# One-hot comparison as one tensor_tensor per table, and products stored per block

### What does this kernel compute?

```python
e = jnp.stack([tbl_0[ids[:, 0]], ..., tbl_25[ids[:, 25]]], axis=1)       # (2048, 26, 128)
all_emb = jnp.concatenate([r_bottom_output[:, None, :], e], axis=1)     # (2048, 27, 128)
gram = jnp.einsum('bfd,bgd->bfg', all_emb, all_emb)
z = gram[:, _TRIU_I, _TRIU_J]                                           # 351 pairs
h = jnp.concatenate([z, r_bottom_output], axis=1)                       # 479 columns
h = jnp.maximum(h @ W_top1 + b_top1, 0.0)                               # 512
h = jnp.maximum(h @ W_top2 + b_top2, 0.0)                               # 256
y = h @ W_top3
```

### Which lines change?

Each table's comparison becomes a single tensor_tensor over all 8 chunks, with the ids and the chunk numbers, both in SBUF, as broadcast inputs. `gram` holds a whole block, is stored once a block, and its copy waits for the stores of the block before. To make room, the ids buffer holds four tables in place of five: the fifth's ids are loaded later, into the place of the first's, and the ids of the first four come in one load, placed behind the next block's first tile. The ids for the first comparisons share the memory of `staged`.

```diff
-        ids32 = sb("ids32", [P, SIDE * NB2], I32)
-        ids_pre = sb("ids_pre", [P, SIDE * NB], I32)
+        ids32 = sb("ids32", [P, (SIDE - 1) * NB2], I32)
         staged = sb("staged", [P, SIDE, TB, P])
+        ids_pre = staged[:, :, :, :].rearrange("p f t n -> p (f t n)").bitcast(I32)
-        gram = sb("gram", [P, TWO, Q])
+        gram = sb("gram", [P, TWO, QB])
+        gram_last = gram[:, :, :].rearrange("p g q -> p (g q)").rearrange("p (t g q) -> p t g q", t=TB, g=TWO)
...
+                if not isinstance(b, int) or b:
+                    wait(sp, onehot_done, PRE + SIDE * b)
+                cols = slice(0, (SIDE - 1) * NB2)
+                sp.dma_start(ids32[:, cols], idx_cols[b][:, cols].to_broadcast((P, (SIDE - 1) * NB2)))                  .then_inc(ids_in[0], 16)
+
+            def load_late_ids(b):
+
+                sp.wait_ge(onehot_done, PRE + SIDE * b + 1)
+                sp.dma_start(ids32[:, 0:NB2], idx_cols[b][:, (SIDE - 1) * NB2:].to_broadcast((P, NB2)))                  .then_inc(ids_in[1], 16)
...
             def block(b):
-                store_tile(b - 1, 1)
+                store_block(b - 1)
+                load_late_ids(b)
                 load_block(b - 1)
+                load_tile(b + 1, 0)
                 load_ids(b + 1)
-                load_tile(b + 1, 0)
-                store_tile(b, 0)
                 load_tile(b + 1, 1)
...
             def compare(onehot_of, ids_of):
 
-                for c in range(VC):
-                    last = dve.tensor_scalar(onehot_of[:, c, :], ids_of, const[0:VP, P + c:P + c + 1], None, ALU.is_equal)
-                last.then_inc(onehot_done, 1)
+                n = onehot_of.shape[2]
+                dve.tensor_tensor(onehot_of, ids_of.rearrange("p (o n) -> p o n", o=1).to_broadcast((VP, VC, n)),
+                                  const[0:VP, P:P + VC].rearrange("p (c o) -> p c o", o=1).to_broadcast((VP, VC, n)),
+                                  ALU.is_equal).then_inc(onehot_done, 1)
...
-            def gram_copy(T):
-
-                wait(dve, gram_stored, STORES * T)
+            def gram_copy(T, t, gram_of):
+
+                if t == 0:
+                    wait(dve, gram_stored, STORES // 2 * T)
```

More of the change, by code:

```diff
@@ L99 @@
           ("pick", 1): (7,), ("pick", 2): (8,), ("pick", 3): (9,), ("pick", 4): ()}
-IDS = slice(0, 3 * NB2), slice(3 * NB2, SIDE * NB2)
-IDS_USED = 3, SIDE
 LAST_STEPS = STEPS[:STEPS.index(("dense", 1)) + 1] + [
@@ L221, in tower @@
         pre_in = sem("pre_in")
-        ids_in = [sem(f"ids_in{h}") for h in range(len(IDS))]
+        ids_in = [sem(f"ids_in{h}") for h in range(2)]
         gathered = [[sem(f"gathered{t}_{k}") for k in range(len(ROWS[t]))] for t in range(TB)]
@@ L252, in load_last_pairs @@
         def load_last_pairs(eng, loads, loaded):
-            eng.wait_ge(gram_stored, STORES * TILES)
+            eng.wait_ge(gram_stored, STORES * RUNS)
             for c, s in loads:
@@ L275, in load_tile, with store_gram @@
                 sp.dma_start(rows[t][:, 0, :], bottom[T]).then_inc(bottom_in[t], 16)
-            def store_gram(T, scratch_of):
-                sp.wait_ge(unit_out, UNITS * (T + 1))
+            def store_gram(tiles, gram_of, scratch_of):
+                sp.wait_ge(unit_out, UNITS * tiles)
                 for s in range(S):
@@ L282, in store_gram, with load_pairs @@
                     own = slice(s // 2 * 64 + at, s // 2 * 64 + at + NF)
[L283 to L288, removed]
+                    sp.dma_start(scratch_of[s, 0:NF, 0:NF, :], gram_of[own, at:at + NF, :]).then_inc(gram_stored, 16)
+                    sp.dma_start(scratch_of[s, 0:NF, NF:GW, :], gram_of[own, at:at + K, :]).then_inc(gram_stored, 16)
+            def load_pairs(stores, pairs_of, scratch_of, bottoms, loaded):
+                sp.wait_ge(gram_stored, STORES * stores)
                 wait(sp, bot_done, bottoms)
@@ L292, in load_pairs, with store_block @@
                         sp.dma_start(pairs_of(c, s), pair_rows_of(scratch_of, c, s)).then_inc(loaded[c], 16)
-            def store_tile(b, t):
-                store_gram(TB * b + t, scratch[b][:, :, :, t * Q:(t + 1) * Q])
+            def store_block(b):
+                store_gram(TB * (b + 1), gram, scratch[b])
             def load_block(b):
-                load_pairs(TB * (b + 1), lambda c, s: pairs[:, c, s, :], scratch[b], b + 1, pairs_in)
+                load_pairs(b + 1, lambda c, s: pairs[:, c, s, :], scratch[b], b + 1, pairs_in)
             def load_raw(n):
@@ L319, in _ @@
                 sp.dma_start(dst[:], src).then_inc(weights_in, 16)
+            load_late_ids(0)
             load_ids(1)
             load_tile(1, 0)
-            store_tile(0, 0)
             load_tile(1, 1)
             def block(b):
-                store_tile(b - 1, 1)
+                store_block(b - 1)
+                load_late_ids(b)
                 load_block(b - 1)
+                load_tile(b + 1, 0)
                 load_ids(b + 1)
-                load_tile(b + 1, 0)
-                store_tile(b, 0)
                 load_tile(b + 1, 1)
@@ L334, in _ @@
                 block(i)
-            store_tile(BLOCKS - 2, 1)
+            store_block(BLOCKS - 2)
+            load_late_ids(BLOCKS - 1)
             load_block(BLOCKS - 2)
             for t in range(TB):
-                store_gram(TB * (BLOCKS - 1) + t, scratch_last[t])
+                store_gram(TB * (BLOCKS - 1) + t + 1, gram_last[:, t, :, :], scratch_last[t])
                 if t == 0:
-                    load_pairs(TILES - 1, lambda c, s: pairs_last[0][:, c, s, :], scratch_last[0], 0, last_pairs_in[0])
+                    load_pairs(BLOCKS, lambda c, s: pairs_last[0][:, c, s, :], scratch_last[0], 0, last_pairs_in[0])
             load_last_pairs(sp, SP_LOADS, last_pairs_in[1])
@@ L649, in onehots @@
             def onehots(b, odd, g, n):
-                dve.wait_ge(ids_in[0 if g < IDS_USED[0] else 1], 16 * (b + 1))
+                dve.wait_ge(ids_in[g // (SIDE - 1)], 16 * (b + 1))
                 if g >= HOT:
@@ L657, in onehots @@
                     dve.wait_ge(group_done, group(b - 1, ("pick", SIDE + g - HOT)) + 1)
-                compare(hot(odd, g)[:, :, 0:n], ids32[0:VP, g * NB2:g * NB2 + n])
-            def gram_copy(T):
-                wait(dve, gram_stored, STORES * T)
+                compare(hot(odd, g)[:, :, 0:n], ids32[0:VP, g % (SIDE - 1) * NB2:g % (SIDE - 1) * NB2 + n])
+            def gram_copy(T, t, gram_of):
+                if t == 0:
+                    wait(dve, gram_stored, STORES // 2 * T)
                 for u in range(UNITS):
                     dve.wait_ge(unit_done, UNITS * T + u + 1)
-                    dve.tensor_copy(gram[:, :, u * UQ:(u + 1) * UQ],
-                                    gram_ps[:, u % 2, 0:UQ * TWO].rearrange("p (q g) -> p g q", g=TWO))\
-                       .then_inc(unit_out, 1)
+                    dve.tensor_copy(gram_of[:, :, u * UQ:(u + 1) * UQ],
+                                    gram_ps[:, u % 2, 0:UQ * TWO].rearrange("p (q g) -> p g q", g=TWO))                       .then_inc(unit_out, 1)
             def cut_low(n):
@@ L673, in cut_low, with block_steps @@
                    .then_inc(part_lo, 1)
-            def block_steps(b, odd, n=NB2):
+            def block_steps(b, odd, last_tile=gram[:, :, 0:Q], n=NB2):
                 for g in range(HOT):
                     onehots(b, odd, g, n)
-                gram_copy(2 * b - 1)
+                gram_copy(2 * b - 1, 1, gram[:, :, Q:QB])
                 for g in range(HOT, SIDE):
                     onehots(b, odd, g, n)
-                gram_copy(2 * b)
+                gram_copy(2 * b, 0, last_tile)
             for u in range(2):
@@ L693, in _ @@
                     cut_low(n)
-            gram_copy(0)
+            gram_copy(0, 0, gram[:, :, 0:Q])
             with dve.Fori(1, BLOCKS // 2) as i:
@@ L697, in _ @@
                 block_steps(2 * i, 0)
-            block_steps(BLOCKS - 1, 1, NB)
-            gram_copy(TILES - 1)
+            block_steps(BLOCKS - 1, 1, gram_last[:, 0, :, :], NB)
+            gram_copy(TILES - 1, 1, gram_last[:, 1, :, :])
 def kernel(**inputs):
```

### What does the profiler show before the change?

One profiled execution on the slowest core, in us unless ns is written; L12 is line 12 of the kernel. 1 busy time (PEld: TensorE's weight loads), 2 busy tenths in 40 slices (PEclk: granted clock), 3 DMA queues, 4 the chain that ended last, 5 costly groups with the idle time before them and its releaser, 6 DMA issues.

```text
span 398.2 us, 9618 instructions
## 1 busy us (share of the span) xinstructions
PE 350.9 (88%) x3508; PEld 295.0 (74%) x3508; DVE 188.9 (47%) x428; ACT 169.4 (43%) x313; POOL 273.2 (69%) x264
## 2 busy tenths in 40 slices
PE   0648987899999996799999997799999999989977
PEld 0646766768877785687978885688878887988856
DVE  3589938471726362263725453254634643632200
ACT  1355626442463317233275317243174415733322
POOL 5778826787777777777577777777377777777020
PEclk9996998999999999799999999699999999999997
DMA  7966854435725374253835374253745375444120
GB/s 189 300 182 184 209 177 72 98 82 145 169 70 100 91 212 86 58 107 76 222 77 102 80 216 92 58 109 79 194 85 105 74 209 106 95 94 126 31 72 6
DMA packets 93137, 48.17 MB, mean 121 GB/s; under 512 B 82548, under 2 KB 84985, under 8 KB 93096
## 3 DMA queue, kind: packets, MB, share of 16 engines
q1 hardware_dynamic: 84758, 30.70, 33.2%
q0 software_dynamic: 8320, 16.86, 16.1%
q10 hardware_dynamic: 18, 0.01, 0.0%
HBM read 38.67 MB, written 8.86 MB: 119 GB/s over the span
## 4 chain that ended last, share of the span: by engine, by line
PE 51%; POOL 20%; issue 11%; DMA 9%; SPq 5%; ACT 3%; DVE 1%; ACTq 0%; POOLq 0%
PE turn_ps L398 24%; POOL rows L368 20%; PE gram_ps L433 10%; PE mlp_ps L465 6%; DMA work<-tbl 5%; PE turn_ps L391 5%; PE mlp_ps L476 4%; SPq L292 2%; DMA rows<-tbl,idx 2%; PE mlp_ps L451 2%; DMA scratch_last<-gram 1%; SPq L256 1%; ACT feat L534 1%; ACT parts L612 1%; SPq L283 1%
## 5 line engine op out<-in xcount | busy, mean ns | idle before, releaser
L368 POOL DMA_INDIRECT rows<-tbl,idx x256 | 270.5, 1057 | 98.2 <-issue 74.4
L398 PE MATMUL turn_ps<-onehot,parts 125*128 125x512 f32 (+1 forms) x720 | 162.9, 382 | 7.1 <-issue 3.5
L398 PEld LDWEIGHTS turn_ps<-onehot,parts 125*128 125x128 f32 x720 | 126.0, 195 | 32.0 <-issue 7.0
L639 DVE TENSOR_SCALAR onehot<-ids,const 125x512 fp32r<-125x512 int32 (+1 forms) x320 | 127.1, 471 | 33.4 <-PE turn_ps L398 33.4
L665 DVE COPY gram<-gram_ps 128x432 f32<-128x432 f32 x64 | 38.8, 607 | 143.2 <-PE gram_ps L433 128.9
L534 ACT ACTIVATE feat<-turn_ps 128x512 f32<-128x512 f32 (+3 forms) x88 | 76.6, 932 | 47.8 <-PE turn_ps L391 47.3
L433 PEld LDWEIGHTS gram_ps<-feat 128*54 128x54 f32 x2048 | 58.7, 138 | 25.2 <-issue 22.0
L433 PE MATMUL gram_ps<-feat 128*54 128x54 f32 x2048 | 63.4, 223 | 15.8 <-issue 7.4
L554 ACT ACTIVATE feat<-turn_ps 128x128 f32<-128x128 f32 x80 | 26.3, 439 | 82.8 <-PE turn_ps L398 80.1
L391 PE MATMUL turn_ps<-const,rows 128*128 128x128 f32 x272 | 43.2, 285 | 19.1 <-DMA rows<-tbl,idx 18.8
L391 PEld LDWEIGHTS turn_ps<-const,rows 128*128 128x128 f32 x272 | 32.7, 145 | 26.5 <-issue 17.2
(11 more groups left out here) (17 smaller groups left out, 63.7 us busy)
## 6 DMA issues: line engine op xcount, KB each, us to landing
ids<-idx_cols SPq DMA_DIRECT2D x8, 768.0 KB
scratch<-gram SPq DMA_DIRECT2D x56, 91.1 KB
work<-tbl SPq DMA_DIRECT2D x10, 448.0 KB
rows<-tbl,idx POOLq DMA_INDIRECT x256, 3.0
ids<-idx_cols SPq DMA_DIRECT2D x8, 512.0 KB
scratch<-gram SPq DMA_DIRECT2D x56, 43.9 KB
pairs<-scratch SPq DMA_DIRECT2D x84, 29.2 KB
rows<-bottom SPq DMA_DIRECT2D x16, 64.0 KB
```

The lines of the kernel that those rows point to most:

```text
L368: pool.indirect_dma_start(rows[t][:, j, :], None, tables[TABLE_AT[j - 1]], bass.IndirectOffsetOnAxis(ap=idx[t][:, j - 1:j], axis=0)).then_ ...
L398: last = pe.matmul(bank, parts[:, x, m, c, :], moving[:, c, :], start=(c == 0 and m == 0), stop=(c == VC - 1 and m == SPLIT - 1))
L639: last = dve.tensor_scalar(onehot_of[:, c, :], ids_of, const[0:VP, P + c:P + c + 1], None, ALU.is_equal)
```

### How long did it take before?

| | |
|---|---|
| time, median of 3 | 401.96 us (399.36 to 404.42) |
| the profiled execution: its own time, and its span | 399.98 us, 398.2 us |
| granted TensorE clock, mean | 0.961 |
| busy share of TensorE matmul / VectorE / ScalarE / GpSimd | 88% / 47% / 43% / 69% |
| the chain that ended last | PE 51%, POOL 20%, issue 11%, DMA 9%, SP's queue 5%, ACT 3% |

### Faster or slower?

The kernel now needs 21.9% more time.

The changed kernel takes 488.06 us (487.46 to 490.69, 10 executions) against 401.20 us (397.92 to 404.42, 10 executions) before: a ratio of 1.219, 95% interval 1.215 to 1.223, so 22% slower.

The account below looks back on a forecast made before the run. TensorE bound the kernel, with GpSimd's gathers a near second bound. Gather losses up 110 us, partly absorbed by 20 us of waits, move the end about 90 us, less 1 or 2 us from stores: 490 us, range 430 to 530.

Parts of the forecast that it names:

- the prediction's rival: A comparison with broadcast operands doesn't hold GpSimd up, gathers all take 0.94 us, kernel ends at about 394 us; faster, 0.08.
- GpSimd as a near second bound: Per block, 32 gathers take GpSimd 43 us against TensorE's 44 us; its 20 us of waits at gates absorb some loss.
- The length of the single comparison: On VectorE, one tensor_tensor over 4096 elements a partition takes up to 4.9 us, taken as 4.5, against 3.26 us before.
- What the length alone costs: The longer comparison on VectorE by itself delays the picks by about 1 us a block.
- What GpSimd loses: Gathers lose some 3.7 us to each of 35 full comparisons, half to short ones: about 140 us in place of 29.
- The displacement of the last gather: The last gather on GpSimd moves by about 90 us, and the kernel's end with it.
- The row at 353.27 us: In the timeline before the change, the prediction took the last gather to be at 353 us.
- The 29 us that the gathers lost before: Before the change, gathers lost about 0.34 us each under the small tensor_scalars, 29 us in all (270.5 less 256 x 0.944).
- the rest of the change: Fewer, longer stores and the dropped store wait give back 1 or 2 us.

### Why was the prediction right?

**The main cause.** The kernel became 22% slower (401.2 to 488.1 us) because a tensor_tensor with both inputs in SBUF holds up a GpSimd gather that starts inside it until it is through: in place of 0.94 us the held gather takes 4.03 us in 21 cases, and up to 5.17 us. During VectorE's 4.42 us instructions GpSimd issues one gather in place of three or four. The 256 gathers took 376.0 us of GpSimd in place of 270.5 us, and the last one came 87.3 us later, with the end 85.7 us later. With the single tensor_tensor a table as the only change to the old kernel the time was 485.4 us; with the eight tensor_scalars put back into the new one it was 407.3 us. With one instruction of 4.48 us that reads one input from SBUF (an accumulating tensor_scalar against one chunk number of the eight, which leaves out part of the comparison) the gathers took 0.956 us each in place of 1.469 us, and the kernel 419.8 us, 1.034 of the old kernel beside it. So the prediction's rival, that the comparison leaves GpSimd alone and the kernel ends at 394 us, is refuted.

The Trainium skill has a reason in "SBUF — State Buffer", section "Who interferes with whom": a VectorE instruction with two SBUF inputs contends with a GpSimd instruction that reads SBUF, because the second input comes through the read interface that both share. The trace agrees: gathers of 4.03 us beside such an instruction, 0.94 us beside the accumulating one with a single input. The same section of the Trainium skill reports a probe in which a tensor_tensor did not stall a DMA, and infers that writing the descriptors needs only the write interface; the indirect gathers here were stalled, and the measurement decides. That the indices are what the gather reads there is inferred, not measured, and no run tells the second SBUF input from the tensor_tensor as such.

**GpSimd as a near second bound.** The forecast was that GpSimd, with 43 us of gathers a block against TensorE's 44 us, had next to no slack. It held: GpSimd went from 20% of the critical chain to 39%, and only 18 us of the longer gathers were absorbed by waits that it had before (98.2 us of idle time before gathers, then 80.0 us, of which some 74 us are the 0.30 us between one gather and the next). The forecast was 20 us.

**The length of the single comparison.** Forecast 4.5 us, measured 4.42 us, where the eight tensor_scalars took 3.26 us. In "VectorE: DVE Perf Modes", section "Why `tensor_tensor` can't do 2×_2P or 4×", the Trainium skill says that a tensor_tensor needs the second read port for its second tensor, so it can't use both ports to read one tensor twice as fast. In agreement with that, here it ran at 1.04 ns an element ((4423 - 2287) / 2048), the tensor_scalars at 0.80 ns with their fixed cost (3260 / 4096).

**What the length alone costs.** The forecast for the longer comparison, apart from GpSimd, was about 1 us a block. With the one-input instruction of the same length the kernel was at 1.034 of the old one, against 1.019 with the tensor_scalars put back: 1.4%, some 6 us over 8 blocks. This is rough: the intervals (1.027 to 1.041, 1.013 to 1.026) nearly touch, and the one-input kernel also had shorter gathers. In its trace TensorE's picks waited for VectorE 8 times, 8.2 us in all.

**What GpSimd loses.** Forecast 140 us in all, in place of 29, as one gather for each of 35 full comparisons that loses 3.7 us, and half of that for the short ones. Measured: 376.0 less 256 x 0.944, which is 134 us. The rule, one gather to a comparison, held; the 3.7 us was high for most of them. Where comparisons follow each other a gather took 4.03 us, 3.1 us over its own time. That the total came so close is partly luck: most gathers at the start of a row of comparisons took 4.3 to 5.1 us, and in the first block four took 5.17 us, 4.2 us over, as a tensor_tensor for `parts` lay between two comparisons and each gather started right with the next one. With the comparison cut in two halves, so that two gathers get through a table, the gathers took 330.4 us and the kernel 445.4 us, so one gather goes through at each boundary between instructions there as well. The displacement of the last gather was forecast at 90 us and was 87.3 us.

**Steps that missed.** The row at 353.27 us was taken for the last gather, and that one is at 368.25 us. The sum used only how far it moves, so the time came out right by it, but a tail counted from that row would have been 15 us too long. The 29 us that the gathers lost before were all put down to the tensor_scalars: in the trace the gathers that met only those lost some 21 us, and nearly all of the rest fell on gathers that also met a tensor_tensor for `parts`. The sum used only the total, which stands. And the rest of the change was to give back 1 or 2 us, by fewer and longer stores and a dropped wait. With the tensor_scalars put back it cost 1.9% (1.3% to 2.6%), some 8 us of 400. The two profiled executions differ by 4.8 us of span (403.0 and 398.2), and 4.5 us of that lie in the last block, where the ids of the fifth table, now loaded behind the block's stores, kept VectorE waiting for 4.17 us; no run changed that load alone. In the changed kernel little of it shows, since GpSimd sets the end there: the comparison alone in the old kernel gave 485.4 us, the whole change 488.1 us.

### What carries over to other kernels?

Fusing many short VectorE instructions into one long one isn't free when GpSimd issues gathers beside it: look at whether the long one is a tensor_tensor that reads both inputs from SBUF, and count the gathers that start while it runs. If two SBUF inputs are needed, cut the work so that VectorE comes to a boundary more often than GpSimd issues a gather (eight pieces of 0.62 us kept the gathers at 0.99 us; two pieces of 2.29 us left them at 1.29 us). That isn't free either: with the eight pieces the kernel was still 7.6% slower than with tensor_scalars, as VectorE then set the pace. And an engine with slack by its busy share (69% here) may have none in the blocks where it is needed: GpSimd's 0.30 us behind each gather is not in that share, and with these 74.4 us it is 87% of the span. Compare its time per block with that of the engine that sets the pace.

### What did the runs show of the hardware that was not expected?

- Beside a one-input instruction of 4.48 us the gathers ran at 0.956 us, better than in the kernel before, where they took a mean of 1.057 us and lost some 21 us in all beside the short tensor_scalars. One SBUF input alone doesn't tell whether VectorE holds GpSimd up: the fast form (0.80 ns an element) does a little, the accumulating form (1.09 ns, 4478 / 4096) doesn't. The same section of the Trainium skill's "SBUF — State Buffer" says that tensor_scalar can enter a mode that takes both ports, though not in the form that also writes its accumulator; the trace agrees, in that only the first form lengthened gathers (mostly up to 1.28 us, against 0.94 us).
- One gather beside the tensor_scalars before the change was held for the rest of their row, 3.26 us, and ended 0.12 us after it; the one ahead of it took 1.28 us. What decides between the two was not tested:

```profile
62.51 6.41 DVE L639 TENSOR_SCALAR onehot<-ids,const 125x512 fp32r<-125x512 int32 x16
...
64.20 1.28 POOL L368 DMA_INDIRECT rows<-tbl,idx  x1 [0.31 <-issue]
...
65.78 3.26 POOL L368 DMA_INDIRECT rows<-tbl,idx  x1 [0.30 <-issue]
```

- A stride of two elements in input and output left the tensor_scalars at 486 ns for 512 columns, where contiguous ones took 483 ns.
- Eight tensor_tensors in a row, one every 0.62 us, left the gathers almost untouched (0.989 us), better than being held up for half an instruction each time would give. Whether that depends on the gathers' own 1.25 us being two of these steps was not tested.
